# A selective-scan block with an FP4 feed-forward on 8 cores: centred down weights, squares summed on ScalarE, other engines for quantizer steps, weight transposes spread over the scan

## The edit

In the strips, the idle transposes per state go from 4 to 2 (none ahead of the last two states); GpSimd makes dB four states ahead instead of two, and scales the weights after states 6, 8 and 10 instead of 10, 11 and 12; TensorE turns the gate and up weights at strips 9 and 11 instead of all three at 13, and starts the sums of the output bias at strips 14 and 15 instead of 15 and 16; the last state is scaled half by ScalarE, half by VectorE. The down weights are turned by a product with (identity - 1/128), so that each row of the down product has zero mean. Behind the strips, ScalarE subtracts the mean ahead of the first rounding, two pairs of small VectorE instructions become one each, GpSimd does the last multiply of the second rounding for tile 0, and the last variance is a sum of squares on ScalarE, with one more column of the product for epsilon.

```diff
-IDLE = 4
+IDLE = 2
+
+AHEAD = 4
 
 WARM = {"hfqT": 70, "hqT": 32}
 
 QUART = 4
-VEC_C = (5, 7, 9, 11, 13, 15)
+VEC_C = (5, 7, 9, 11, 13)
...
-            "wM": 1, "oT": 2, "oc": 2, "w0": 3, "w1": 2, "w2": 1, ("sb", 0): 4, ("sb", 1): 3,
+            "wM": 1, "oT": 2, "oc": 2, "w0": 3, "w1": 3, "w2": 2, ("sb", 0): 2, ("sb", 1): 3,
...
-            dB_of(0)
-            dB_of(1)
+            for state in range(AHEAD):
+                dB_of(state)
             for s in range(NS):
-                if s + 2 < NS:
-                    dB_of(s + 2)
                 if EARLY + s < NB:
                     product_of(EARLY + s)
-                if s in (10, 11, 12):
-                    part = s - 10
+                if s + AHEAD < NS:
+                    dB_of(s + AHEAD)
+                if s in (6, 8, 10):
+                    part = (6, 8, 10).index(s)
...
+            pool.wait_ge(S["low2_ready"], 1)
+            pool.wait_ge(S["sc2_ready"], 1)
+            nc.gpsimd.tensor_tensor(blocks(hht[:, 0]), blocks(hht[:, 0]), spread(sc2[:, 0]), ALU.mult).then_inc(S["hq_ready"], 1)
+            for j in range(C):
+                pool.wait_ge(S["var5"], j + 1)
+                nc.gpsimd.tensor_tensor(rs345[:, j, 2, 0:1], var5[:, j:j + 1], halves[:, 2:3],
...
-                for j in range(C):
+                for j in range(C if state < NS - 1 else 1):
...
+                if s in (10, 12):
+                    w = (10, 12).index(s)
+                    act.wait_ge(S["wT_ready"], w + 1)
+                    nc.scalar.activation(wguT[:, w, :], bank[BANK[f"w{w}"]][:, 0:F], ACT.Copy).then_inc(S["wT_read"], 1)
...
+                act.wait_ge(S["mv4"], j + 1)
+                nc.scalar.activation(zc[:, j], z1[:, j], ACT.Identity, bias=mv345[:, j, 1, 0:1],
+                                     scale=-1.0).then_inc(S["zc_ready"], 1)
...
+                act.wait_ge(S["down_ready"], j + 1)
+                nc.scalar.activation(squares[:, j], bank[BANK["down", j]][:, 0:DM + 1], ACT.Square, scale=DM ** -0.5,
+                                     accum_out=var5[:, j:j + 1]).then_inc(S["var5"], 1)
...
-            end_states(0)
             pe.wait_ge(S["E_ready"], 6)
             exponents(4)
+            end_states(0)
...
-                    warm(n, 16 if state == 0 else IDLE)
+                    warm(n, 16 if state == 0 else IDLE if state < NS - 2 else 0)
                     pe.wait_ge(S["scan_done"], DT * (state + 1))
                     for j in range(C):
+                        into = bank[DECAY[0] if state == NS - 1 and j == 1 else n]
                         for dt in range(DT):
-                            last = transposed(bank[n][:, j * DI + dt * P:j * DI + (dt + 1) * P],
+                            last = transposed(into[:, j * DI + dt * P:j * DI + (dt + 1) * P],
                                               hs[:, state % HSR, dt, j * P:(j + 1) * P])
-                    last.then_inc(S["hT2_ready"], 1)
+                        if j == C - 1 or state == NS - 1:
+                            last.then_inc(S["hT2_ready"], 1)
...
-                if s in (NS - 1, NS):
-                    j = s - NS + 1
-                    pe.wait_ge(S["row_in"], 16)
-                    pe.wait_ge(S["wT_read"], 1)
-                    nc.tensor.matmul(bank[BANK["sb", j]][:, 0:2 * DM], ones[:, 0:P], srb[:, :], start=True, stop=False)
...
+                if s in (9, 11):
+                    w = (9, 11).index(s)
+                    pe.wait_ge(S["wq_ready"], w + 1)
+                    if w == 1:
+                        pe.wait_ge(S["wT_read"], 1)
+                    for i, (f, m) in enumerate(FT):
+                        last = transposed(bank[BANK[f"w{w}"]][:, f:f + m], wt[0:m, (w * NF + i) * DM:(w * NF + i + 1) * DM])
+                    last.then_inc(S["wT_ready"], 1)
                 if s == 13:
                     pe.wait_ge(S["wq_ready"], 3)
                     pe.wait_ge(S["outsr_ready"], 1)
-                    pe.wait_ge(S["start_ready"], NQ)
-                    for w in range(3):
-                        for i, (f, m) in enumerate(FT):
-                            if w < 2:
-                                last = transposed(bank[BANK[f"w{w}"]][:, f:f + m], wt[0:m, (w * NF + i) * DM:(w * NF + i + 1) * DM])
-                            else:
-                                last = transposed(bank[BANK["w2"]][0:m, i * DM:(i + 1) * DM],
-                                                  wt[:, 2 * NF * DM + f:2 * NF * DM + f + m])
-                        last.then_inc(S["wT_ready"], 1)
+                    pe.wait_ge(S["centre_ready"], 1)
+                    for i, (f, m) in enumerate(FT):
+                        last = nc.tensor.matmul(bank[BANK["w2"]][0:m, i * DM:(i + 1) * DM], wt[:, 2 * NF * DM + f:2 * NF * DM + f + m],
+                                                centre[:, :], start=True, stop=True)
+                    last.then_inc(S["wT_ready"], 1)
+                if s in (14, 15):
+                    j = 15 - s
+                    pe.wait_ge(S["row_in"], 16)
+                    pe.wait_ge(S["wT_read"], 2 if j == 1 else 4)
+                    nc.tensor.matmul(bank[BANK["sb", j]][:, 0:2 * DM], ones[:, 0:P], srb[:, :], start=True, stop=False)
...
+                nc.tensor.matmul(bank[BANK["down", j]][:, DM:DM + 1], ones[:, 0:P], epsr[:, :], start=True, stop=True)
...
-            by_C(NS - 1)
+            dve.wait_ge(S["hT2_ready"], NS + 1)
+            dve.wait_ge(S["hc_used"], NS - HC)
+            nc.vector.tensor_tensor(hc[:, (NS - 1) % HC, 1], bank[DECAY[0]][:, DI:2 * DI],
+                                    Ct[:, 1, NS - 1:NS].broadcast_to([P, DI]), ALU.mult).then_inc(S["hc_vec"], 1)
...
-                nc.vector.tensor_scalar(ve345[:, j, 1, 0:1], mv345[:, j, 1, 1:2], EPS, 36.0, ALU.add, ALU.mult)
-                nc.vector.tensor_scalar(ve345[:, j, 1, 1:2], mv345[:, j, 1, 1:2], EPS, (LEAST * NUDGE) ** 2, ALU.add,
-                                        ALU.mult).then_inc(S["mv4"], 1)
-            for j in range(C):
-                nc.vector.tensor_scalar(zc[:, j], z1[:, j], mv345[:, j, 1, 0:1], None, ALU.subtract).then_inc(S["zc_ready"], 1)
+                dve.wait_ge(S["times_ready"], 1)
+                nc.vector.scalar_tensor_tensor(ve345[:, j, 1, 0:2], mv345[:, j, 1, 1:2].broadcast_to([P, 2]), EPS, times[:, :],
+                                               ALU.add, ALU.mult).then_inc(S["mv4"], 1)
             dve.wait_ge(S["zc_ready"], C)
             nc.vector.tensor_reduce(flat(amax), blocks(flat(zc)), AX.X, ALU.max, apply_absolute_value=True
                                     ).then_inc(S["am_ready"], 1)
             dve.wait_ge(S["am_ready"], 1)
-            for j in range(C):
-                dve.wait_ge(S["rs4"], j + 1)
-                nc.vector.tensor_scalar(recip[:, j], amax[:, j], NUDGE / 6.0, rs345[:, j, 1, 1:2], ALU.mult,
-                                        ALU.max).then_inc(S["rc_ready"], 1)
-            dve.wait_ge(S["rc_ready"], C)
+            dve.wait_ge(S["rs4"], C)
+            nc.vector.scalar_tensor_tensor(recip[:, :, :], amax[:, :, :], NUDGE / 6.0, rs345[:, :, 1, 1:2].broadcast_to([P, C, LB]),
+                                           ALU.mult, ALU.max).then_inc(S["rc_ready"], 1)
...
-                dve.wait_ge(S["low2_ready"], j + 1)
-                dve.wait_ge(S["sc2_ready"], j + 1)
-                nc.vector.tensor_tensor(blocks(hht[:, j]), blocks(hht[:, j]), spread(sc2[:, j]), ALU.mult).then_inc(S["hq_ready"], 1)
+            dve.wait_ge(S["low2_ready"], C)
+            dve.wait_ge(S["sc2_ready"], C)
+            nc.vector.tensor_tensor(blocks(hht[:, 1]), blocks(hht[:, 1]), spread(sc2[:, 1]), ALU.mult).then_inc(S["hq1_ready"], 1)
...
-                moments(2, j, bank[BANK["down", j]][:, 0:DM])
-                nc.vector.tensor_scalar(ve345[:, j, 2, 0:1], mv345[:, j, 2, 1:2], EPS, None, ALU.add).then_inc(S["mv5"], 1)
-                nc.vector.tensor_scalar(dmc[:, j], bank[BANK["down", j]][:, 0:DM], mv345[:, j, 2, 0:1], None,
-                                        ALU.subtract).then_inc(S["dm_ready"], 1)
                 dve.wait_ge(S["rs5"], j + 1)
-                dve.wait_ge(S["dm_ready"], j + 1)
                 dve.wait_ge(S["x1_ready"], j + 1)
-                nc.vector.scalar_tensor_tensor(out[:, j], dmc[:, j], rs345[:, j, 2, 0:1], x1[:, j], ALU.mult,
+                nc.vector.scalar_tensor_tensor(out[:, j], bank[BANK["down", j]][:, 0:DM], rs345[:, j, 2, 0:1], x1[:, j], ALU.mult,
```

More of the change, by code:

```diff
@@ L100, in program @@
         ident = sb("ident", [P, P])
+        centre = sb("centre", [P, P])
+        epsr = sb("epsr", [1, 1])
         mask64 = sb("mask64", [P, G64])
@@ L103, in program @@
         halves = sb("halves", [P, 4])
+        var5 = sb("var5", [P, C])
+        times = sb("times", [P, 2])
         wraw = sb("wraw", [P, WW])
@@ L145, in program @@
         hqT = sb("hqT", [P, C, NF, P])
-        dmc, out = sb("dmc", [P, C, DM]), sb("out_sb", [P, C, DM])
```

(64 more changed lines are left out.)

## The program it belongs to

```python
# x: (4, 512, 128); d_inner 256, 16 states
h = layernorm(layernorm(x)) * g + b;  h = h + h @ sq_w + sq_b
u, z = split(h @ in_proj_w);  u = silu(causal_conv4(u) + conv_b)
dt, B, C = split(u @ x_proj_w);  delta = softplus(dt @ dt_w + dt_b)
state_t = exp(delta*A) * state_(t-1) + delta*B*u;  y = sum_n(state*C) + u*D
y = (y * silu(z)) @ out_proj_w;  y = y * (y @ srw_w + srw_b)
x = x + layernorm(layernorm(x) + res_scale * y)
# feed-forward: q() rounds each block of 16 to FP4 (E2M1) with scale max/6
v = q(layernorm(x));  h = silu(v @ q(w_gate).T) * (v @ q(w_up).T)
x = x + layernorm(q(h) @ q(w_down).T)
```

## The kernel as it stood

| what | value |
|---|---|
| time, median of 3 runs (range) | 95.45 us (95.38 to 95.55) |
| profiled execution: its own time, and the span of its slowest core | 95.48 us, 93.7 us |
| spans of the 8 cores | 91.6 to 93.7 us |
| mean granted TensorE clock of the cores | 0.959 to 0.998 |
| busy: PE, DVE, ACT, POOL | 86%, 73%, 53%, 55% |
| strips: first scan starts, the last of `Y` is summed | 28.7 us, 65.6 us |

### Its profile

How to read it: one execution, slowest core, us unless ns; L and a number is a source line. 1 busy time by engine, 2 the same in 40 slices (tenths; PEclk the granted TensorE clock), 3 DMA queues, 4 the chain that set the end, 5 groups by cost and what they waited for, 6 DMA issues and landing times.

```text
span 93.7 us, 1824 instructions; the slowest of 8 cores (91.6 to 93.7 us)
## 1 busy us (share of the span) xinstructions
PE 80.6 (86%) x663; PEld 66.9 (71%) x663; DVE 68.2 (73%) x162; ACT 49.7 (53%) x108; POOL 51.7 (55%) x67
## 2 busy tenths in 40 slices
PE   2999999999899795968999988999799959966840
PEld 2998885567668574758799877976699936954720
DVE  2581399599987996939989999652488852999361
ACT  0914267949787589799796766971110212321100
POOL 5279960004996979989899999300025850110040
PEclk9999999999999999999999999999999999998555
DMA  1985000000665655000000000000000000000000
GB/s 33 169 247 150 0 0 0 7 7 24 199 80 154 193 135 124 0 0 0 7 3 0 0 0 0 7 0 0 0 0 0 7 0 0 3 0 0 0 28 28
DMA packets 3805, 3.76 MB, mean 40 GB/s; under 512 B 506, under 2 KB 2772, under 8 KB 3796
## 3 DMA queue, kind: packets, MB, share of 16 engines
q1 hardware_dynamic: 3236, 3.17, 13.3%
q10 hardware_dynamic: 560, 0.48, 2.7%
HBM read 3.50 MB, written 0.15 MB: 39 GB/s over the span
## 4 chain that ended last, share of the span: by engine, by line
PE 49%; DVE 20%; POOL 11%; ACT 9%; issue 7%; POOLq 1%; DVEq 0%; ACTq 0%
PE bank L485 25%; PE bank L569 7%; POOL dB L310 6%; ACT bank L411 3%; DVE hs L837 3%; POOL wt L322 3%; PE bank L582 2%; PE bank L528 2%; PE bank L519 2%; ACT E L403 2%; PE bank L511 2%; PE bank L716 2%; ACT hc L419 2%; DVE st L857 2%; POOL E L212 1%
## 5 line engine op out<-in xcount | busy, mean ns | idle before, releaser
L485 PE MATMUL bank<-ident 128*128 128x128 f32 x240 | 33.7, 293 | 4.3 <-ACT hc L419 2.6
L485 PEld LDWEIGHTS bank<-ident 128*128 128x128 f32 x240 | 29.3, 151 | 8.3 <-ACT hc L419 3.7
L837 DVE TENSOR_TENSOR_SCAN hs<-bank,h0T,dB 128x256 f32<-128x256 f32 x32 | 21.8, 730 | 1.0 <-ACT bank L411 0.9
L310 POOL TENSOR_TENSOR dB<-du,Bbc 128x512 f32<-128x512 f32 x16 | 20.3, 1276 | 0.0
L411 ACT ACTIVATE bank<-delta,negA 128x256 f32<-128x256 f32 x32 | 14.0, 477 | 4.7 <-DVE hs L837 4.6
L212 POOL TENSOR_TENSOR E<-E,duT 128x512 f32<-128x512 f32 x8 | 10.2, 1276 | 2.0 <-ACT E L403 2.0
L403 ACT ACTIVATE E<-bank 128x512 f32<-128x512 f32 x16 | 9.0, 598 | 2.7 <-PE bank L569 2.7
L485 PE MATMUL bank<-ident,hs 128*128 128x128 f32 x64 | 9.7, 273 | 0.0
L485 PE MATMUL bank<-ident,hc 128*128 128x128 f32 x64 | 9.5, 273 | 0.0
L569 PE MATMUL bank<-diagA,rest 64*128 64x256 f32 x64 | 8.8, 399 | 0.3 <-ACT E L403 0.3
L419 ACT ACTIVATE hc<-bank,Ct 128x256 f32<-128x256 f32 x20 | 8.3, 468 | 0.5 <-PE bank L485 0.5
(11 more groups left out here) (146 smaller groups left out, 115.6 us busy)
## 6 DMA issues: line engine op xcount, KB each, us to landing
Bbc<-b_rows SPq DMA_DIRECT2D x7, 256.0 KB, 4.0
head<-in_head ACTq DMA_DIRECT2D x1, 320.0 KB, 5.3
Bbc<-b_rows SPq DMA_DIRECT2D x2, 128.0 KB, 4.3
wraw<-in_w_down SPq DMA_DIRECT2D x1, 176.0 KB, 4.5
xs<-in_x SPq DMA_DIRECT2D x1, 128.0 KB, 2.5
xs<-in_x ACTq DMA_DIRECT2D x1, 128.0 KB, 3.1
wraw<-in_w_gate SPq DMA_DIRECT2D x1, 128.0 KB, 3.9
wraw<-in_w_up SPq DMA_DIRECT2D x1, 128.0 KB, 3.9
```

What stands on the lines that cost most here:

```text
L310: nc.gpsimd.tensor_tensor(dB[:, state % HR], du1[:, :, :], row, ALU.mult).then_inc(S["dB_ready"], 1)
L485: return nc.tensor.matmul(out, src, ident[0:m, 0:m], start=start, stop=stop, is_transpose=True)
L837: nc.vector.tensor_tensor_scan(hs[:, state % HSR, dt], bank[DECAY[state % 2]][:, dt * W:(dt + 1) * W], dB[:, state % HR, dt], h0T[:, q, dt ...
```

## Timing with the edit

The edit saved 3.7% of the run time.

The changed kernel takes 92.22 us (median of 4 runs, 91.42 to 92.95) where the kernel before takes 95.50 us (median of 4, 95.38 to 95.55): ratio 0.963, 95% interval 0.957 to 0.969. The forecast was 92.9 us, range 91.7 to 94.7. The profiled execution took 91.42 us; its slowest core spans 89.6 us.

A forecast was written before the change was run, and what follows sets the result against it. TensorE was taken to set the pace in the last strips, GpSimd and VectorE after the change, with all behind them serial. Gains 1.5 + 1.0 - 0.4 + 0.45 = 2.55 us gave 92.9 us, range 91.7 to 94.7.

The forecast's parts named there:

- VectorE and GpSimd would bound the strips: In the last strips: with idle transposes cut and the weights' transposes spread, these two engines set the pace instead of TensorE.
- scan 15 would start 1.5 us sooner: End of the strips: scan 15 starts near 59.3 us instead of 60.78, taking back 1.5 us of VectorE's idle time.
- the late start: Ahead of the strips: end_states(0) behind an exponents block may start the first scan later; 0.4 us taken off.
- GpSimd's last dB: In the strips: with the same work but fewer waits, it should end near 58 us instead of 59.3.
- VectorE's idle time between scan 0 and scan 15: In the strips: estimated at about 2.5 us ahead of scan 15, of which 1.5 is taken back.
- Another 1.0 us from scan 15 to the gating: End of the strips: TensorE sums Y 1.0 us sooner, without one 0.62 us bias product and the idle transposes between.
- All changes behind the strips together: Behind the strips, taken as all serial: instruction savings less the loss from GpSimd's multiply, together 0.45 us gained.
- The first rounding: Behind the strips: one instruction instead of two saves 0.19 us, ScalarE's centring and the merged variance steps about 0.15.
- The multiply on GpSimd: Second rounding of tile 0: takes about 0.25 us longer than VectorE's 0.53; TensorE's tail starts there, so 0.15 lost.
- The last norm: At the end: squares and a small add replace the statistics and their aggregation (0.22 and 0.19 us), saving 0.25 us.
- the sum along the shown chain: Behind the strips: everything taken as serial, so step savings and the multiply's loss add up to 0.45 us.
- The way to the other side: In the strips: fewer idle transposes let TensorE's clock fall, each transpose takes twice as long, about 97 us; slower: chance 0.10.

## Afterwards

### Why the prediction was right, and where its sizes were off

The kernel went from 95.50 to 92.22 us where 92.9 was forecast. The main cause is TensorE's work in the strips. With the idle transposes put back (four ahead of each state instead of two, and none ahead of the last two) the changed kernel took 95.34 us, 0.9995 of the kernel before. On cores whose granted clock stays at full level to the end, that moves the gating, the first step behind the strips, back by 2.4 us, of the 3.5 us that the last output had gained. But they do it only together with the spreading of the weights: the idle transposes cut alone in the kernel before gave 93.58 us (gating 1.46 us sooner), and the changed kernel with the weights' scaling and transposes put back together, and with dB two states ahead, took 94.12 us. The stretches below are all from cores at full clock, unless said otherwise.

**VectorE and GpSimd would bound the strips, and scan 15 would start 1.5 us sooner but for the late start.** The mechanism was right, the size low: without the late start it is 1.92 us (from scan 0 to scan 15, the scans of the first and the last state, 32.10 us before and 30.18 after). Of this 1.09 came up to scan 12, by the idle transposes alone, in every experiment that left them cut. The other 0.83 us lie between scan 12 and scan 15, 5.88 us before and 5.05 after, where VectorE is now busy without a pause. With the idle transposes put back that stretch was 5.34 us, and TensorE was busy 5.31 of 5.33 us in it. With only the idle transposes cut in the kernel before it was 6.08 us, longer than before: TensorE waited 0.95 us for GpSimd's third scaling, then turned nine slices of the weights at once, while VectorE waited behind them. The gating came 1.46 us sooner with the idle transposes cut alone, 0.04 us later with all the rest alone (the late first scan, of 0.6 us, in it), and 2.37 us sooner with both. GpSimd's last dB ended 1.34 us sooner, counted from the backward scan of the step sizes ahead of the strips, where 1.3 was forecast; VectorE's idle time between scan 0 and scan 15 was 3.8 us before, where 2.5 was the estimate, and 2.1 after.

**Another 1.0 us from scan 15 to the gating, as a bias product of 0.62 us and the idle transposes are gone from between.** The size came out (4.87 to 3.84 us, 1.03), and so did the account: of two bias products behind the start of scan 15 one is left, and no idle transposes. But the two do not add up as separate gains. With the idle transposes back the stretch was 4.87 us again, though one bias product stood ahead of scan 15: TensorE had no gap, and turned scan 15 1.55 us after its end instead of 0.77. With only the idle transposes cut in the kernel before it was 4.27. So they give 0.6 alone, the other parts nothing without them, and both together 1.03, net of a loss of 0.25: the product with the centring matrix in place of a plain transpose, which the forecast did not count.

**Moving the first start states behind a block of exponents costs 0.4 us.** It costs 0.58. With that order put back, scan 0 and everything behind it came 0.58 to 0.6 us sooner, to the last output. This part of the change is a plain loss, though 91.94 us against 92.22 is within the spread of the runs.

**All changes behind the strips together give 0.45 us.** This term was mis-sized most: from the gating to the last output the kernel gained 1.14 us at full clock. The parts are these:

- The first rounding (ScalarE's centring and the merged VectorE instructions) gained 0.26 us (19.24 us from the gating to the turn of tile 0, TensorE's transposes of its rounded hidden rows, before; 18.98 with tile 0's multiply on VectorE), where 0.19 + 0.15 was forecast.
- The multiply on GpSimd was forecast to lose 0.15. It does delay the turn of tile 0, by 0.33, but frees VectorE to copy tile 0's third slice before TensorE asks for it, which gives 0.40 back: with the multiply on VectorE again, the last output came 0.06 us later, not sooner.
- The last norm was forecast to gain 0.25 from shorter steps. At full clock it gained 0.81, since before it VectorE took tile 1's statistics only after tile 0's output, which waits for GpSimd (product done at 88.20 us, statistics at 88.79).

The step that failed is the sum along the shown chain. It was read on a core at half clock, where the later product hid this wait (1.41 us from product to output, against 1.95 at full clock), and it took VectorE's order as free. On a core at half clock the forecast for the norm is right: with the old norm put back the changed kernel took 1.41 us there instead of 1.14, so it gains 0.27. Such cores end last in most runs, and the centring product costs 0.25 us in the strips, so that little of the 0.81 us shows in the time: with the old norm put back it was 92.43 us, not told apart from 92.22. On core 3, at half level at the end both before and after, gating to last output went from 25.72 to 24.86 us, a gain of 0.86. The fall came 20.4 us behind the gating before and 21.2 after, so part of this 0.86 can be the clock; how much, no run shows. The Trainium skill, in "Perfetto Trace Analysis", section "Tensor Engine Instruction (MATMUL, LD_WEIGHTS)", says that ScalarE, VectorE and GpSimd take their instructions strictly in order. The trace agrees: tile 1's data are there for 0.59 us before VectorE, which has tile 0's output ahead of them, takes them.

**The way to the other side: the clock falls in the strips.** It did not. With two idle transposes per state, in the profiled run of the changed kernel and in those of the experiments that kept them at two, the granted clock of the strips stayed at full level on all 8 cores; the first fall on any core came at 83 us.

What is left open: part of the timed difference is the clock of the last 6 to 8 us. In the profiled run with the idle transposes put back six of eight cores had a mean granted clock of 0.957 to 0.961, and their last output came 72.2 to 72.4 us after the backward scan where the core at full clock had 70.56; in that of the changed kernel none was below 0.966. It is not a matter of one kernel or the other: in 9 of 10 runs with the idle transposes back and in 3 of 4 of the changed kernel at least one core had a mean under 0.965. But there were up to six such cores in a run with them back, and one at most in a run of the changed kernel. No run shows whether the idle transposes bring the fall on or the earlier end escapes it.

### What to carry to other kernels

Idle work that is there to keep an engine's clock up is free only while that engine waits: price it again in each stage, and take it out first where the engine's pieces follow each other without a gap. Where two engines limit a stretch side by side, a cut on one shows its full gain only with the cut on the other, so try them together before dropping either. In a tail of two tiles, ask of each engine in the chain what the other tile has put ahead of it in its queue: a longer instruction on an engine that is free can pay for itself. And read such a tail on cores at either clock: a wait that one hides can be the other's limit.

### What the runs showed of the hardware

Between the output product and the rounded rows TensorE runs 70 transposes of the identity, 7.80 us, and the granted clock stays at 1.00. The row of after, core 5, by stretch (length in us; busy us and instructions of PE, PEld, DVE, ACT, POOL; then the clock), and TensorE's timeline:

```profile
65.70:74.00 8.30, 7.85 (x71) 7.56 (x69) 6.71 (x26) 1.61 (x5) 5.06 (x10) 1.00 0.00 0
```

```profile
65.74 7.80 PE L507 MATMUL bank<-ident 128*128 128x128 f32 x70
```

The Trainium skill says in "TensorE: Matmul & The Clock Gate", section "Part 4: PE-mode transpose", that transposes do not bring the full clock. Here the full level stays through 70 of them, 0.11 us each (7.80 / 70); whether they would also bring it back from the half level no run here shows.

Reading ScalarE's accumulated sum is an instruction of its own, of 0.20 us; with the 0.28 us of the squares it overlaps in part, and GpSimd starts 0.45 us after the squares do (86.19 to 86.64). At half clock the six matmul instructions of a down product take 1.65 us (core 3 of the changed kernel, 84.15 us) instead of 0.94.
